# Two graph layers over one adjacency matrix: paired chunks as 2x2 block products with seven multiplications

### What does this kernel compute?

```
x    [8192, 64] f32,   adj [8192, 8192] f32,   weight, W [64, 64] f32

x = layernorm(x + (adj @ x) @ weight)            # layer 1
a = adj + I;  deg = a.sum(1);  dinv = deg ** -0.5 where deg > 0, else 0
x = layernorm(x + ((dinv[:, None] * a * dinv[None, :]) @ x) @ W)   # layer 2
```

### Which lines change?

Each 64-column product becomes two of 32 columns, with an output in one quarter of the partitions of a bank; an ordinary use has eight of them instead of four. Two chunks that are used for both layers form a batch. In each, the 2x2 blocks are two tiles of columns by two halves of rows, and two tiles by two halves of the features; seven block products per layer replace eight. Four block sums of the adjacency are made in place by VectorE once the direct products have read the blocks (`sum_quads`), four feature sums go to a buffer of three sets (`mix`), and the seven accumulated products are combined once per row block and layer (`combine`, with ScalarE copying the first). The batches follow one another with other uses between them: layer 1 alone, kept, and again. There are 17 slots instead of 19, and both slots of a batch are held until its sums are used. The slots give room to `held` and `mixes`.

```diff
-SLOTS = 19
+BATCH = 2
+SLOTS = 17
 X_SLOTS = 2
-PAIRS = 3
+T_BUFFERS = 3
 TURN_LAG = 2
-KEPT_LAG = 6
-AGAIN_FROM = 10
+FIRST_FILL = 7
+SECOND_FILL = 1
+LAST_FILL = 5
 X_LOADS = 4
 COLS = 512
 BLOCK = 2 * COLS
 GROUP = 2
-def again_in(b, blocks):
-    mixed_in = {blocks - 3: (0,), blocks - 2: (1, 2), blocks - 1: (3,)}
-    if b < blocks:
-        return [(t, range(t + 2, b)) for t in mixed_in.get(b, ())]
-    by_then = {t: first for first, ts in mixed_in.items() for t in ts}
-    return [(t, range(by_then.get(t, t + 2), blocks)) for t in range(blocks - 2)]
+QUARTER = 32
+BANKS = 8
+ONE, KEPT, AGAIN, TURN = 3, 4, 5, 6
+D_BANK, E_BANK = (7, 1), (0, 2)
+P1, P2, P4 = (0, 2), (1, 3), ((2, 3), (0, 1))
+P3, P5, P6, P7 = (1, 3), (3, 1), (0, 2), (2, 0)
...
+    def fill_of(b):
+        mine = [("use", 1, one_bank[b], b, c) for j in range(b + 2, blocks) for c in chunks(j)]
+        if b == 4:
+            return mine + again(0, (2, 3), AGAIN)
+        if b == 5:
+            others = again(1, (3, 4), AGAIN)
+            return others[:per_block] + mine + others[per_block:]
+        if b == 6:
+            return again(0, (4,), AGAIN) + again(2, (4, 5), ONE)
+        if b == 7:
+            return again(0, (5,), AGAIN) + again(1, (5, 6), ONE) + again(3, (5, 6), AGAIN)[:-1]
...
+        fill = fill_of(b)
+        if b:
+            fill_with(take(fill, FIRST_FILL))
+            if b > 1:
+                for c in chunks(b - 1):
+                    step("use", 2, KEPT, b - 2, c)
+                end(2, KEPT, b - 2, False)
+                fill_with(take(fill, SECOND_FILL))
+            kept = [("use", 2, KEPT, b - 1, c) for c in chunks(b - 1)]
+            first = [take(fill, 1) for _ in kept]
+            fill = [use for n, one in enumerate(first) for use in (kept[n], *one)] + fill
+        batches = b * per_block // BATCH
+        left = sum(use[0] == "use" for use in fill) - (LAST_FILL if b == last else 0)
+        for n in range(batches):
+            step("direct", b, n)
+            if n:
+                step("sums", b, n - 1)
+            fill_with(take(fill, (n + 1) * left // batches - n * left // batches))
+        if batches:
+            step("sums", b, batches - 1)
+            steps.append(("combine", b))
+        fill_with(fill)
+        for j in (b + 1, b):
+            if j < blocks:
+                for c in chunks(j):
+                    step("use", 1, one_bank[b], b, c)
+        end(1, one_bank[b], b)
...
+                near = [abs(s - loads[load][2]) < 16 for _, s in free for load in load_of[n][-1:]]
+                after, s = free.pop(near.index(True) if near else 0)
...
+        yz = sb("yz", [P, 2, TILES, D])
+        y, z = yz[:, 0], yz[:, 1]
 
         g = sb("g", [P, TILES, D])
         dinv = sb("dinv", [P, TILES])
         agg_sb = sb("agg_sb", [P, COLS])
+        held = sb("held", [P, 2, COLS])
+        mixes = sb("mixes", [P, T_BUFFERS, 4, 2, BATCH, QUARTER])
...
-            def add(layer, pair, s, c, first, last):
-                stationary = y if layer == 1 else z
+            def product(bank, q, stationary, moving, first, last):
+                return pe.matmul(banks_ps[quarter(q), bank, :], stationary, moving,
+                                 start=first, stop=last)
+            def use(layer, bank, s, c, first, last):
                 for k in range(CHUNK_TILES):
                     for a in range(2):
-                        mm = pe.matmul(banks_ps[half(a), 2 * pair + layer - 1, :],
-                                       stationary[:, c * CHUNK_TILES + k, :],
-                                       slots[:, s, k, COLS * a:COLS * a + COLS],
-                                       start=first and k == 0, stop=last and k == CHUNK_TILES - 1)
+                        for h in range(2):
+                            mm = product(bank, 2 * a + h,
+                                         yz[:, layer - 1, c * CHUNK_TILES + k, quarter(h)],
+                                         slots[:, s, k, COLS * a:COLS * a + COLS],
+                                         first and k == 0, last and k == CHUNK_TILES - 1)
                 return mm
 
-            def turn(layer, n):
+            def direct(i, n, slots_of, first, last):
+                for u, s in enumerate(slots_of):
+                    c = n * BATCH + u
+                    for layer in range(2):
+                        for k, where in enumerate((P1, P2)):
+                            product(D_BANK[layer], where[layer],
+                                    yz[:, layer, c * CHUNK_TILES + k, 0:QUARTER],
+                                    slots[:, s, k, 0:COLS], first and u == 0,
+                                    last and u == BATCH - 1)
+                pe.wait_ge(features_mixed, 4 * i + 4)
+                for layer in (1, 0):
+                    for u, s in enumerate(slots_of):
+                        mm = product(D_BANK[layer], P4[layer][u], mix_of(i, 3)[:, layer, u],
+                                     slots[:, s, 1, COLS:2 * COLS], first, last)
+                return mm
+            def sums(i, slots_of, first, last):
+                pe.wait_ge(quads_summed, 4 * i + 2)
+                for u, s in enumerate(slots_of):
+                    for layer in range(2):
+                        product(E_BANK[layer], P5[layer], mix_of(i, 0)[:, layer, u],
+                                slots[:, s, 1, COLS:2 * COLS], first and u == 0,
+                                last and u == BATCH - 1)
+                        product(E_BANK[layer], P7[layer], mix_of(i, 1)[:, layer, u],
+                                slots[:, s, 0, COLS:2 * COLS], first and u == 0,
+                                last and u == BATCH - 1)
+                pe.wait_ge(quads_summed, 4 * i + 4)
+                for u, s in enumerate(slots_of):
+                    tile = (batches[i][1] * BATCH + u) * CHUNK_TILES
+                    for layer in range(2):
+                        product(E_BANK[layer], P6[layer], mix_of(i, 2)[:, layer, u],
+                                slots[:, s, 0, 0:COLS], first and u == 0,
+                                last and u == BATCH - 1)
+                        mm = product(E_BANK[layer], P3[layer],
+                                     yz[:, layer, tile + 1, QUARTER:2 * QUARTER],
+                                     slots[:, s, 1, 0:COLS], first and u == 0,
+                                     last and u == BATCH - 1)
+                return mm
+            def turn(layer, b, n):
...
+                    b = step[1]
+                    act.wait_ge(chunk_used, n_stream)
+                    act.wait_ge(halves_turned, 2 * n_end)
+                    for q in range(2):
+                        nc.scalar.copy(agg_sb[quarter(q)], banks_ps[quarter(P1[0]), D_BANK[0], :]
+                                       ).then_inc(firsts_copied, 1)
...
+            def mix(i):
+                _, n = batches[i]
+                tiles = yz[:, :, n * BATCH * CHUNK_TILES:(n + 1) * BATCH * CHUNK_TILES, :].rearrange(
+                    "p l (u k) (h d) -> p l u k h d", k=CHUNK_TILES, h=2)
+                (e1, f1), (e2, f2) = [[tiles[:, :, :, k, h] for h in range(2)] for k in range(2)]
+                t1, t3, t2, t4 = (mix_of(i, which) for which in range(4))
+                if i >= T_BUFFERS:
+                    dve.wait_ge(chunk_used, batch_done[i - T_BUFFERS])
+                v.tensor_tensor(t1, f1, e1, ALU.subtract).then_inc(features_mixed, 1)
+                v.tensor_tensor(t3, f2, f1, ALU.subtract).then_inc(features_mixed, 1)
+                dve.wait_ge(features_mixed, 4 * i + 1)
+                v.tensor_tensor(t2, f2, t1, ALU.subtract).then_inc(features_mixed, 1)
+                dve.wait_ge(features_mixed, 4 * i + 3)
+                v.tensor_tensor(t4, e2, t2, ALU.subtract).then_inc(features_mixed, 1)
+            def sum_quads(i):
+                s0, s1 = sorted(loads[load][2] for load in load_of[direct_done[i] - 1])
+                two = slots[:, s0:s1 + 1:s1 - s0]
+                a11, a21 = two[:, :, 0, 0:COLS], two[:, :, 0, COLS:2 * COLS]
+                a12, a22 = two[:, :, 1, 0:COLS], two[:, :, 1, COLS:2 * COLS]
+                dve.wait_ge(chunk_used, direct_done[i])
+                v.tensor_tensor(a22, a21, a22, ALU.add).then_inc(quads_summed, 1)
+                v.tensor_tensor(a21, a11, a21, ALU.subtract).then_inc(quads_summed, 1)
+                dve.wait_ge(quads_summed, 4 * i + 2)
+                v.tensor_tensor(a11, a22, a11, ALU.subtract).then_inc(quads_summed, 1)
+                dve.wait_ge(quads_summed, 4 * i + 3)
+                v.tensor_tensor(a12, a12, a11, ALU.subtract).then_inc(quads_summed, 1)
+            def combine(b):
+                dve.wait_ge(firsts_copied, 4 * b)
+                folds = ((0, 0, D_BANK, P2), (1, 1, E_BANK, P6), (3, 1, E_BANK, P7),
+                         (2, 3, D_BANK, (P4[0][0], P4[1][0])), (1, 1, E_BANK, P5),
```

(250 more changed lines are left out.)

65 lines of the change are left out of this document (21 added, 44 removed).

### Where does the old version spend its time?

How to read it: one execution, slowest core, us unless ns; L and a number is a source line. 1 busy time by engine, 2 the same in 40 slices (tenths; PEclk the granted TensorE clock), 3 DMA queues, 4 the chain that set the end, 5 groups by cost and what they waited for, 6 DMA issues and landing times.

```text
span 963.0 us, 9695 instructions
## 1 busy us (share of the span) xinstructions
PE 937.9 (97%) x4376; PEld 326.2 (34%) x4376; DVE 116.5 (12%) x321; ACT 42.0 (4%) x97; POOL 0.2 (0%) x4
## 2 busy tenths in 40 slices
PE   7997989999999999999999999999999999999996
PEld 4441323333333333333333333333333333333332
DVE  2100200200020002000200003000003000012443
ACT  2100000000000000000000000000000000000211
POOL 0000000000000000000000000000000000000000
PEclk9999999999999999999999999999999999999998
DMA  9999999999989988995899986999996999989994
GB/s 349 421 421 422 421 421 421 421 421 422 421 337 424 422 316 315 423 415 214 308 424 353 423 364 248 423 382 413 410 340 249 404 395 351 339 320 418 421 422 183
DMA packets 50873, 361.58 MB, mean 375 GB/s; under 512 B 5648, under 2 KB 5776, under 8 KB 7312
## 3 DMA queue, kind: packets, MB, share of 16 engines
q1 hardware_dynamic: 49680, 358.86, 92.8%
q10 hardware_dynamic: 1152, 2.10, 0.6%
HBM read 358.84 MB, written 2.10 MB: 375 GB/s over the span
## 4 chain that ended last, share of the span: by engine, by line
PE 87%; DMA 12%; DVE 1%; issue 0%; ACT 0%; DVEq 0%
PE banks_ps L372 82%; DMA slots<-adj_chunks 11%; PE banks_ps L360 3%; PE banks_ps L391 1%; PE banks_ps L385 1%; DMA work<-params 0%; DVE work L565 0%; DVE work L557 0%; DVE g L581 0%; ACT agg_sb L446 0%; PE banks_ps L339 0%; PE banks_ps L345 0%; DVE work L504 0%; DVE work L500 0%; DVE sums L576 0%
## 5 line engine op out<-in xcount | busy, mean ns | idle before, releaser
L372 PE MATMUL banks_ps<-slots,y 128*64 128x512 f32 x2048 | 468.2, 594 | 12.3 <-DMA slots<-adj_chunks 10.9
L372 PE MATMUL banks_ps<-slots,z 128*64 128x512 f32 x2048 | 463.3, 593 | 0.0
L372 PEld LDWEIGHTS banks_ps<-slots,y 128*64 128x64 f32 x2048 | 146.2, 137 | 302.3 <-issue 269.3
L372 PEld LDWEIGHTS banks_ps<-slots,z 128*64 128x64 f32 x2048 | 146.3, 137 | 288.7 <-issue 288.6
L557 DVE TENSOR_TENSOR work<-banks_ps,dinv 128x256 f32<-128x256 f32 x36 | 15.2, 423 | 485.8 <-PE banks_ps L385 485.5
L446 ACT COPY agg_sb<-banks_ps 128x512 f32<-128x512 f32 x26 | 15.2, 586 | 777.8 <-PE banks_ps L372 764.1
L526 DVE TENSOR_TENSOR g<-banks_ps,g 128x512 f32<-128x512 f32 x8 | 5.5, 692 | 324.3 <-PE banks_ps L391 324.3
L360 PE MATMUL banks_ps<-work,slots 128*128 128x384 f32 x64 | 24.9, 552 | 0.8 <-DVE from_agg L506 0.8
L360 PEld LDWEIGHTS banks_ps<-work,slots 128*128 128x128 f32 x64 | 13.0, 213 | 12.3 <-issue 3.6
L391 PEld LDWEIGHTS banks_ps<-from_agg,agg_sb 64*128 64x128 f32 x128 | 12.1, 187 | 6.5 <-issue 6.5
L391 PE MATMUL banks_ps<-from_agg,agg_sb 64*128 64x128 f32 x128 | 13.7, 285 | 0.0
(11 more groups left out here) (48 smaller groups left out, 76.8 us busy)
## 6 DMA issues: line engine op xcount, KB each, us to landing
slots<-adj_chunks SPq DMA_DIRECT2D x340, 1024.0 KB, 11.0
slots<-xT_halves SPq DMA_DIRECT2D x4, 512.0 KB, 7.0
out<-g ACTq DMA_DIRECT2D x8, 256.0 KB, 7.2
work<-params SPq DMA_DIRECT2D x1, 224.0 KB, 2.5
```

Of the source, the lines that this page charges most:

```text
L372: mm = pe.matmul(banks_ps[half(a), 2 * pair + layer - 1, :], stationary[:, c * CHUNK_TILES + k, :], slots[:, s, k, COLS * a:COLS * a + COL ...
```

### How long did it take before?

| | |
|---|---|
| median of 3 runs | 964.8 us (963.66 to 965.11) |
| profiled execution, its own time | 964.78 us |
| its span in the profile | 963.0 us |
| mean granted TensorE clock | 0.997 |
| TensorE busy | 937.9 us (97%) |
| TensorE weight loads busy | 326.2 us (34%) |
| VectorE busy | 116.5 us (12%) |
| ScalarE busy | 42.0 us (4%) |
| adjacency loads | 340 of 1 MB, 11.0 us from issue to landing |
| DMA | 361.58 MB, mean 375 GB/s; the queue of these loads 92.8% |

### What was predicted before the run?

The prediction took TensorE to bound the kernel from about 100 us on. 964.8 - 48 + 5 + 6 + 3 gave about 931 us, lowered to 928 with some of these hidden; range 912 to 962.

### Did it help?

Change in run time: -3.9%.

The changed kernel takes 927.04 us (median of four runs, 926.43 to 927.19) against 964.23 us for the kernel before, run beside it. The ratio is 0.9612, 95% interval 0.9596 to 0.9629: 37.2 us less. The profiled execution has a span of 925.4 us at a mean granted TensorE clock of 0.998.

What follows compares the result with a forecast made beforehand.

Steps and rivals of the forecast that it cites:

- Four narrow products stream side by side: TensorE product passes: four 32-column products were expected to stream side by side, so that eight again cost 1.71 us a use.
- The feared case: TensorE products: only two narrow ones stream at a time, 0.427 us each, kernel near 1,740 us; chance of slower 0.28.
- 48 us of products: TensorE, paired chunks: one product in eight left out for both layers, 224 narrow products of 0.213 us, 48 us.
- 5 us hidden by loads in the first row blocks: First three block rows: loads are the longer side there, so 5 us of the 48 were taken back.
- 6 us for fuller slots and block edges: Slots and block edges: 6 us of the gain taken back for fuller slots and block edges.
- 3 us for pairs that wait for VectorE: Pairs: VectorE's added sums fit narrowly beside TensorE's work, so 3 us were added for pairs that wait.
- the shading: Whole kernel: the sum of about 931 us was lowered to 928, with some of the losses hidden.
- its 6 us against 7.1 to 8.5 us of TensorE a pair: Last block rows: VectorE's block and feature sums take some 6 us a pair, TensorE's work 7.1 to 8.5; fits narrowly.

### Why was the prediction right?

The kernel went from 964.2 to 927.0 us; 928 was predicted. The main cause of the gain: TensorE sets the pace, and 224 of its 32-column products are left out. Put back alone they cost 45.7 us (972.8 against 927.0), and 47.6 us where every load after a slot's first was halved, so that nothing waits for loads (952.6 against 905.0).

- **Four narrow products stream side by side.** This was the step on which the case hung, read from an isolated use of 8 passes in 1.94 us with weight loads in pairs. It held. The kernel before with its products cut to 32 columns and nothing else changed took 965.1 us against 964.0, with 16 passes in 1.92 us and the weight loads in fours. The feared case, two at a time and 1,740 us, did not come. The Trainium skill, TensorEngine Tiling (Array Packing), "Available Configurations", lists a 128x32 arrangement of four tiles; the trace agrees, with four weight loads every 0.43 us. The Trainium skill, TensorE: Matmul & The Clock Gate, "Why this matters for your kernels", gives three column tiles of 32, at 512 columns, a speedup of 2.38. No run here timed one product alone, so this is not tested; the trace shows four passes starting every 0.43 us, where two wide ones did.
- **48 us of products.** 47.6 measured, the same. The prediction had TensorE set the pace from about 100 us on; the trace of the kernel before has it idle for another 6.1 us between 98 and 181 us, and busy without a gap only from there.
- **5 us hidden by loads in the first row blocks.** The mechanism is right, the term was too large: full loads hide 1.9 us of the eighth product (47.6 less 45.7).
- **6 us for fuller slots and block edges.** This term was too small: the two together measured 8.7 us. Loads cost the new order 3.7 us more than the old even with eight products (972.8 less 952.6 is 20.2; 964.0 less 947.5 is 16.5). It is lost early: up to the turn of row block 2 loads cost the eight-product kernel 20.2 us in the traces and the kernel before 17.3, and from there to row block 7 neither loses any more. What the 3.7 us consist of was not split by a run, so that the fuller slots are not shown as their cause; 3.1 us of waiting at the first pair (two chunks used together) are in the trace, where both have to land before any product starts. The other 5.0 us are what the new structure costs with halved loads (952.6 less 947.5): 2.9 us of waits at the ends of row blocks, 1.3 us of additional transposes, and 0.8 us not found.
- **3 us for pairs that wait for VectorE.** This step named the wrong place. Pairs do not wait: VectorE's block sums cut to a thirtieth of their columns took 227 us off VectorE and left the kernel at 926.5 us. What waits for VectorE is the end of a row block, the 2.9 us above. There VectorE adds up the seven products in 16 steps of 0.69 us, and in three row blocks TensorE stands idle for 1.0 us before it turns (transposes) the rows.

The measured terms are 47.6 - 1.9 - 3.7 - 5.0 = 37.0 us. That they meet the measured gain checks nothing, since they are differences of the same six medians (the kernel before at 964.0 us) and have to add up to it; the runs behind each median spread by 0.6 to 1.9 us, and the traces give 0.8 and 2.9 us at the turn of row block 2 for the two terms of loads, so each term is good to about 1 us. The predicted terms, 48 - 5 - 6 - 3 = 34 us, gave 931 us and were shaded to 928, on the guess that some losses hide. So the mechanism of the gain was right, but that the time came within 1 us of 928 is in part luck: two terms were too large (5 for 1.9, 3 for none), one too small (6 for 8.7), and the shading made up the rest.

Timeline of the changed kernel at the end of row block 4, TensorE alone, and then from its chain of waits:

```profile
439.42 15.66 PE L423 MATMUL banks_ps<-slots,yz 128*32 128x512 f32 x144
456.04 1.71 PE L493 MATMUL banks_ps<-from_agg,agg_sb 64*128 64x128 f32 x16 [0.96 <-DVE agg_sb L805]
```

```profile
438.90 0.60 PE banks_ps L487 x4
...
439.58 0.58 ACT agg_sb L582
...
441.38 0.59 ACT held L585
441.99 0.69 DVE agg_sb L711
442.70 0.70 DVE held L711
...
452.74 0.69 DVE held L711
...
453.46 0.43 DVE work L758
...
454.83 0.43 DVE g L769
...
455.29 0.70 DVE agg_sb L805
```

A layer 2 turn, made by TensorE at 438.9 us (L487), stands at both ends of this chain. ScalarE's copies that start the combining wait for it in program order (L582), and the 16 additions follow from 442.0 to 453.4 us under TensorE's products. Behind them in VectorE's order stands the finish of that same turn (L758, L769, to 455.3), and only then the sum that this row block's turn needs. It comes 0.96 us too late. Row blocks 5 and 6 have the same chain and the same 0.96 us. Row blocks 2 and 7 have no such turn in the way: there the sum is ready at 259.8 and 834.6 us, and TensorE comes to the turn at 262.2 and 837.2 without a wait. By the chain it is this order that costs, three times; a run with another order was not made.

VectorE came close to its limit in the pairs too. Timeline of the changed kernel, VectorE, two pairs of the last row block:

```profile
743.03 1.23 DVE L693 TENSOR_TENSOR slots<-slots 128x1024 f32<-128x1024 f32 x1 [1.85 <-PE banks_ps L423]
...
746.68 1.23 DVE L698 TENSOR_TENSOR slots<-slots 128x1024 f32<-128x1024 f32 x1
...
747.83 0.28 DVE L679 TENSOR_TENSOR mixes<-yz 128x128 f32<-128x128 f32 x1
...
749.04 1.23 DVE L693 TENSOR_TENSOR slots<-slots 128x1024 f32<-128x1024 f32 x1 [0.19 <-PE banks_ps L423]
```

A pair's sums take 4 x 1.22 + 4 x 0.29 = 6.0 us of VectorE, and these two pairs stand 6.0 us apart, with no other use between. VectorE is free for 0.19 us there. The prediction set its 6 us against 7.1 to 8.5 us of TensorE a pair, which counts in other uses; two neighbouring pairs leave almost nothing. VectorE keeps up, since other uses of 1.71 us stand between most pairs.

### What carries over to other kernels?

Where TensorE is full and another engine idle, products can be bought with block sums: one in eight of the paired products here, worth 48 us of TensorE for 409 us more of VectorE, of which the 274 us of block sums held up nothing. The timeline of an isolated use shows by how its weight loads group how many products of that width stream side by side; for a narrower product it gives only a guess, and the kernel before with nothing but narrower products tests it. Then price what surrounds the trade: what loads cost more in the new order (3.7 us here), and the combining and additional turns (5.0 us).

### What did the runs show of the hardware?

- Four weight loads of 128x32 that start together take 0.13 us in all; two of 128x64 take 0.14. Halving the width cut one from 137 to 110 ns. As four overlap where two did, twice as many loads (8,472 against 4,376, the kernel before with narrow and with wide products) were busy for 296 us of the span against 326. In full windows they hid under the passes: 62 us of weight loads in 200 us, with TensorE busy for 200.00.
- VectorE's float32 additions on 1,024 elements per partition, both inputs and the output in the slots, took 1.22 us each. With halved loads, at 212 GB/s over the span instead of 390, they took the same (1,223 against 1,224 ns for the first of the four). DMA moved 417 GB/s between 100 and 300 us with VectorE busy for 99 us of it, against 411 with VectorE busy for 23: neither slowed the other in a way that these runs can tell.
